# Where the projections stand in an attention pipeline of slots, and which PSUM bank the values use

**Profiler page.** How to read it: one execution, slowest core, us unless ns; L and a number is a source line. 1 busy time by engine, 2 the same in 40 slices (tenths; PEclk the granted TensorE clock), 3 DMA queues, 4 the chain that set the end, 5 groups by cost and what they waited for, 6 DMA issues and landing times.

```text
span 2390.4 us, 50624 instructions
## 1 busy us (share of the span) xinstructions
PE 2196.2 (92%) x14352; PEld 1956.1 (82%) x14352; DVE 2023.7 (85%) x4936; ACT 1719.8 (72%) x3651; POOL 1596.6 (67%) x1608
## 2 busy tenths in 40 slices
PE   5999999988899999998989999999798999999978
PEld 4888888877688888887778888888786888888867
DVE  6899999985799898998479999999757999899974
ACT  2887878783488777888358787778745878777863
POOL 3777777771577777876267777777526777777742
PEclk8999999999899999999989999999998999999999
DMA  4221222221222222222022122222202222112221
GB/s 123 53 57 48 56 57 56 50 69 45 59 52 57 54 54 52 52 56 80 27 71 54 48 53 55 56 52 56 71 28 70 56 57 52 50 52 56 56 67 36
DMA packets 83626, 134.73 MB, mean 56 GB/s; under 512 B 11792, under 2 KB 29840, under 8 KB 83344
## 3 DMA queue, kind: packets, MB, share of 16 engines
q1 hardware_dynamic: 83344, 131.26, 20.7%
HBM read 59.91 MB, written 4.19 MB: 27 GB/s over the span
## 4 chain that ended last, share of the span: by engine, by line
PE 50%; issue 22%; DVE 16%; POOL 6%; ACT 4%; DMA 1%; DVEq 1%; POOLq 0%; SPq 0%; ACTq 0%
PE zp L389 18%; PE mb L389 16%; PE sc L389 10%; PE tp L448 6%; DVE e_sb L810 4%; POOL v_sb L1086 3%; DVE raw L775 3%; ACT sg L606 2%; DVE raw L774 2%; DVE wt L729 1%; POOL e_sb L1041 1%; DVE acc L831 1%; POOL sg L1022 1%; DVE zt L729 1%; DVE wqkv L794 1%
## 5 line engine op out<-in xcount | busy, mean ns | idle before, releaser
L1041 POOL TENSOR_TENSOR e_sb<-e_sb,sg 128x128 f32<-128x128 f32 (+7 forms) x512 | 707.6, 1382 | 191.2 <-ACT e_sb L612 188.8
L389 PE MATMUL sc<-qk 128*128 128x512 f32 (+2 forms) x2304 | 557.6, 369 | 15.9 <-DVE neg_max L816 9.3
L389 PE MATMUL zp<-wt,v_sb 128*128 128x256 f32 x3840 | 515.6, 288 | 18.6 <-DVE acc L831 16.7
L389 PEld LDWEIGHTS zp<-wt,v_sb 128*128 128x128 f32 x3840 | 495.4, 195 | 39.1 <-issue 23.8
L729 DVE TENSOR_TENSOR wt<-tp,wt 128x512 fp32r<-128x512 f32 (+3 forms) x768 | 400.7, 549 | 61.0 <-ACT wt L589 55.9
L612 ACT ACTIVATE e_sb<-e_sb,neg_max 128x128 f32<-128x128 f32 (+7 forms) x512 | 397.7, 777 | 56.4 <-DVE neg_max L816 55.9
L810 DVE CUSTOM_DVE_ANT_0 e_sb<-sc,sg 128x128 f32<-128x128 f32 (+7 forms) x512 | 384.2, 750 | 62.5 <-POOL sg L1022 59.6
L389 PEld LDWEIGHTS sc<-qk 128*128 128x128 f32 x2304 | 378.3, 191 | 69.2 <-DVE neg_max L816 11.5
L606 ACT ACTIVATE sg<-sc 128x128 bf16<-128x128 f32 (+7 forms) x512 | 335.1, 654 | 102.4 <-PE sc L389 102.0
L589 ACT ACTIVATE wt<-tp 128x512 fp32r<-128x512 f32 (+3 forms) x768 | 346.8, 487 | 85.9 <-PE tp L448 77.7
L389 PE MATMUL mb<-xt,wqkv 128*128 128x512 f32 x1440 | 381.9, 401 | 19.3 <-DVE raw L775 14.2
(11 more groups left out here) (75 smaller groups left out, 2850.3 us busy)
## 6 DMA issues: line engine op xcount, KB each, us to landing
swp<-raw SPq DMA_DIRECT2D x512, 128.0 KB, 2.3
w_stage<-w_attn SPq DMA_DIRECT2D x136, 256.0 KB, 3.1
e_sb<-x SPq DMA_DIRECT2D x5, 1024.0 KB, 5.3
bias_sb<-biases SPq DMA_DIRECT2D x34, 130.0 KB, 2.1
acc<-x SPq DMA_DIRECT2D x4, 1024.0 KB, 5.4
out<-acc SPq DMA_DIRECT2D x8, 512.0 KB, 3.6
swp<-w_gu SPq DMA_DIRECT2D x8, 352.0 KB, 3.3
raw<-w_gu SPq DMA_DIRECT2D x8, 352.0 KB, 5.0
```

What stands on the lines that cost most here:

```text
L389: last = nc.tensor.matmul(dst, stat[a], mov[c], start=start and n == 0, stop=stop and n == 2, skip_group_check=not check)
L1041: nc.gpsimd.tensor_tensor(e, e, sg_tile(tile), ALU.mult).then_inc(w_ready, 1)
```

**Old kernel.**

| what | before |
| --- | --- |
| median of 3 | 2394.9 us (2393.06 to 2395.13) |
| the profiled execution, its own time | 2392.14 us |
| its span in the profile | 2390.4 us |
| mean granted TensorE clock | 0.978 |
| PE busy | 2196.2 us, 92% |
| DVE busy | 2023.7 us, 85% |
| ACT busy | 1719.8 us, 72% |
| POOL busy | 1596.6 us, 67% |

**Computes.**

```python
q = rotary(ln(x) @ W_Q + b_Q); k = rotary(ln(x) @ W_K + b_K); v = ln(x) @ W_V + b_V
scores = where(causal, q @ k.T / sqrt(128), 0)
sgn = sign(scores)
attn_w = sgn * exp(sgn * scores - max(abs(scores)))
attn = attn_w / (sum(abs(attn_w)) + 1e-6)
x = x + (attn @ v) @ W_O + b_O
x = x + down(silu(gate(ln(x))) * up(ln(x)))     # 704 hidden, integer weights with scales
```

**Modification.** With slots counted modulo 8, the four q and k projections of the next head move from slots 0, 2, 4, 5 to 7 (of the head before), 1, 3, 5. The two value units of a head move from 6, 7 to 6 and 0, and they are written to the upper half of a score bank that no score tile uses at that time, in place of `mb`; the scores of tiles 4 and 5, which use those halves next, wait for the values' reader. The low part of the values is taken three slots after their projection in place of two, and behind the low part of z, on ScalarE as well the high part of z comes first. The weight chunks are split in slots 9, 11, 14, 20 in place of 9, 13, 18, 20. The amount of work is the same.

```diff
-PJ_SLOTS, VP_SLOTS = (0, 2, 4, 5), (6, 7)
+VP_SLOTS = (0, 6)
-W_SPLIT_SLOTS = (9, 13, 18, 20)
+W_SPLIT_SLOTS = (9, 11, 14, 20)
...
 def pj_at(slot, last):
-    if slot < 0 or slot % TILES not in PJ_SLOTS or (last and slot >= SLOTS - TILES):
+    at = slot + 1
+    if at < 0 or at % 2 or (last and at >= SLOTS - TILES):
         return None
-    head, c = slot // TILES + 1, PJ_SLOTS.index(slot % TILES)
+    head, c = at // TILES + 1, at % TILES // 2
...
+        def v_bank(slot):
+            return sc[:, 1 if slot % TILES == 0 else 0, 512:1024]
...
-            def project_v(n, ring, unit, bank=None):
-                if bank is None:
-                    wait_bank()
-                    bank = mb
+            def project_v(n, ring, unit, bank):
...
                 last.then_inc(vp_ready, 1)
-                bank_user[0] = (vraw_ready, n + 1)
-            def scores(tile, it):
+            def scores(tile, it, last=False):
                 head, i = tile // TILES, tile % TILES
+                vp = vp_at(TILES * head + (0 if i == 5 else -2), last)
+                if i in (4, 5) and vp:
+                    pe.wait_ge(vraw_ready, it * ITER_VP + vp[0] + 1)
...
+                project_qk(b * BATCH_PJ + 4, 0, 1, 0)
                 for s in range(FIRST_SLOT):
...
             def slot(s, it, last):        # ScalarE
+                if s % 2 == 0 and s >= 4 and not (last and s - 4 >= SLOTS):
+                    z_high((s - 4) // 2, it)
                 vp = vp_at(s - 2, last)
                 if vp:
                     n, pair, unit = vp
                     v_high(it * ITER_VP + n, pair % 2, unit)
-                if s % 2 == 0 and s >= 4 and not (last and s - 4 >= SLOTS):
-                    z_high((s - 4) // 2, it)
...
                     maxima(s + 1, it)         # VectorE
-                vp = vp_at(s - 2, last)
+                if projected_out:
+                    z_low((s - 4) // 2, it)
+                vp = vp_at(s - 3, last)
                 if vp:
                     n, pair, unit = vp
                     v_low(it * ITER_VP + n, pair % 2, unit)
-                if projected_out:
-                    z_low((s - 4) // 2, it)
...
-                    v_bias(it * ITER_VP + n, pair % 2)
+                    v_bias(it * ITER_VP + n, pair % 2, v_bank(s - 1))
```

More of the change, by code:

```diff
@@ L481, in slot @@
                 if not (last and s + 2 >= SLOTS):
-                    scores(s + 2, it)
+                    scores(s + 2, it, last)
                 if s % 2 == 0 and s >= 4 and not (last and s - 4 >= SLOTS):
@@ L491, in slot @@
                         pe.wait_ge(ws_lo, it * ITER_WS + W_CHUNKS * (pair + 1) - 1 + WS_RING)
-                    project_v(it * ITER_VP + n, pair % 2, unit)
+                    project_v(it * ITER_VP + n, pair % 2, unit, v_bank(s))
                 if pj:
@@ L558, in _ @@
                     it = b * ITERS + g
-                    bank_user[0] = (parts_done, it * ITER_PJ + pj_at(FIRST_SLOT - 1, False)[0] + 1)
+                    bank_user[0] = (parts_done, it * ITER_PJ + pj_at(FIRST_SLOT - 2, False)[0] + 1)
                     for s in range(FIRST_SLOT, FIRST_SLOT + SLOTS):
@@ L776, in rotate_parts, with v_bias @@
                     .then_inc(parts_done, 1)
-            def v_bias(n, ring, bank=None):
+            def v_bias(n, ring, bank):
                 dve.wait_ge(vp_ready, n + 1)
                 dve.wait_ge(v_lo, n + 1)
-                bank = mb if bank is None else bank
                 for j in range(2):
```

**Effect.** Slower: a run takes 4.8% more time than it did.

The change made the kernel slower: 2511.2 us (2506.7 to 2515.2, median of 4) against 2395.0 us in the same comparison, a ratio of 1.0485 with a 95% interval of 1.0463 to 1.0506, so about 116 us.

A forecast was written before the change was run, and what follows sets the result against it. TensorE was taken to set the time in the attention stretches, VectorE close behind, with only TensorE's idle time to win. Sum: -34 at `mb`, -5 at z, +26 in slots 2 to 4, so -13 us, about 2382 us, range 2355 to 2410.

The forecast's parts named there:

- The queue at `mb` goes: At bank `mb`: TensorE's waits, 27.6 us behind rotary products and 6.8 us behind the values' bias, nearly all leave, -34 us.
- The values' subtraction no longer stands ahead of z, minus 5 us: At the low part of z: a 1.09 us subtraction leaves one slot of eight, -5 us of 45.6 us waits.
- Slots 2 to 4 return 26 us: In slots 2 to 4 VectorE becomes the later engine; half to two thirds of what is freed returns, +26 us.
- the rotary pair and the split of `wo`: VectorE's pair, about 1.5 us, falls on slots 2 and 4, once in two heads on `wo`'s split (cast 1.45 us).
- The way to slower: Slots 2 to 4 cost over 0.7 us per head, 45 us against 34, ending near 2406 us; slower 0.32.

**Why the prediction was wrong.**

The prediction was 2382 us with a range of 2355 to 2410, and the time was 2511. Three steps failed: a term entered as a gain had the wrong sign, the term of what comes back was much too small, and the moved weight splits were put at nothing.

**Main cause.** VectorE's work was moved out of slots where it had slack into slots where it has none. (For the first move below VectorE's idle time shows this, for the second it is read from the cost.) Two moves make up the loss of 4.85 points (hundredths of the time before). The low part of the values was taken three slots after their projection in place of two, so in slots 1 and 3 (modulo 8) in place of 0 and 2: with this line alone taken back the kernel took 2434.7 us in place of 2511.2, 3.0 points. And the weight splits went from slots 9, 13, 18, 20 to 9, 11, 14, 20: that line alone, put into the kernel before, took it to 2446.8 us, 2.4 points. The values' new slots and banks gave back 0.8 points. With the splits in 9, 11, 14, 20 and the low part in slots 0 and 2, the projections at every second slot cost nothing that can be told from zero (2434.7 against 2430.2 us); with splits in 9, 13, 14, 20 they cost 36 us (2455.4 against 2419.2), and the low part one slot later 32.5 (2487.9 against 2455.4). So the shares hold beside the splits that the change has; beside the old split slots the new projections were not tried.

**"The queue at `mb` goes": right, but not as time won.** The prediction took 34 us off. TensorE's waits of 27.6 us for the rotary products at `mb` are gone from the list after. The 6.8 us for the values' bias were no part of that queue: they stand at the start of a batch entry, before its first value products, and grew there to 20.7, five waits of up to 4.5 us. TensorE's value products come once in every odd slot and mark the time. When only the projections' slots differ, 25 us are gained between those of slots 5 and 7, and 22 come back in the other stretches. Taking a wait from TensorE won time only where the next thing that it waits for was ready earlier too, and that also comes from VectorE.

**"The values' subtraction no longer stands ahead of z, minus 5 us": the wrong sign, and the step that failed most.** This is the subtraction that makes the low part of the values. In the kernel before the two of a head stood in slots 0 and 1, and the prediction counted that slot 0 loses one, and not that slot 3 gets one. Slot 0 had little to give: of TensorE's 45.6 us of waits for z before, 3.4 lie between the value products of slot 7 and slot 1. After the change, slots 0 and 2 are where VectorE is idle for 70 of the 75.8 us in which it waits for the projection; with the subtractions in slots 0 and 2 that idle time is 1.3 us in all. In slot 3 a subtraction, 0.91 us in the head looked at, stands ahead of z and of the accumulation, and in seven of sixteen heads also ahead of a split. In place of the 5 us forecast as won, one slot later cost 76.5 us.

**"Slots 2 to 4 return 26 us": the right place, the wrong size.** The stretch from the value products of slot 3 to those of slot 5 grew by 115 us, from 487 to 602, four times the term of 26, and the other three stretches together by 6. The prediction had named the rotary pair and the split of `wo` (the output projection's weights). They are there, at about half of the term: in a kernel with the new projections but with the values' low part in slots 0 and 2 and the split of slot 11 in 13, this stretch took 503 us, 15 more than before, of which 12 stand in heads 3, 7, 11 and 15, where the rotary pair meets the split of `wo` (7.57 to 8.32 us). The cast of `wo` itself became faster, 417 ns against 1454. In those four heads, which have neither of the two new splits, the whole change even won 0.3 us a head. What the prediction had put at nothing, without a reason, were the new splits in slots 11 and 14: alone on the kernel before they cost 56 us.

**Seventeen us stand in one head in sixteen.** In the last head of a batch entry VectorE also prepares the weights of the feed-forward part. In all seven kernels with a split in slot 14 one of these instructions takes 2.83 us in place of 0.88, and TensorE waits behind it. In all 28 cases it began 0.19 us after the start of a multiplication of GpSimd that takes 2.27 us, and ended 0.75 us after that one's end. From slot 5 to slot 7 this head took 8.20 us before and 11.26 after, and with the next stretch it lost 17 us over the four batch entries.

**The costs do not add.** Over the heads 2, 4, ... 14, where a split can stand in slot 3, the stretch from slot 3 to 5 takes 7.04 us in the mean with neither the values' low part nor the split there, 7.69 with the split, 7.58 with the low part, and 9.50 with both (all with the new projections). That part of it is slack that is used up once is argued. Another part is that the instructions become longer: in the twelfth head the split's cast and subtraction take 0.64 and 1.14 us with the low part elsewhere and 1.39 and 1.52 with it, beside GpSimd's multiplication and addition. The traces of the eight kernels show what lengthens the cast. 342 casts met no GpSimd instruction and took 0.41 to 0.43 us. 514 began while GpSimd multiplied `e_sb`; none of them ended before the multiplication did, and the 440 that had over 0.2 us of it ahead ended 0.28 to 0.29 us after it and took 0.48 to 1.70 us. The Trainium skill, "SBUF — State Buffer", section "SBUF: two separate sides", says that VectorE, in a two-port mode or with two inputs from SBUF, and GpSimd lock one port pair between them, for a whole instruction, while the other blocks. The traces agree for the cast by these numbers. No run took GpSimd's work away, so how much of the kernel's time the lengthening costs is not shown.

**TensorE's clock took a part that I had not counted.** The granted clock fell from 0.978 to 0.959 of full speed on average. The clock's record has 105 us of the span at half speed (1.2 GHz) before and 206 us after, and with the values' low part taken back 126 us. The same matmuls kept TensorE busy 40.5 us longer, and 9.3 us longer with the low part taken back. One case, at the edge of the loop over four heads: TensorE had stood idle from 329.1 us for 2.71 us, the record has half speed from 330.8 to 337.7 us, and the next three groups ran slowly, six score products in 2.91 us against about 1.65 elsewhere:

```profile
331.82 1.32 PE L452 MATMUL tp<-id_sb,e_sb 128*128 128x128 f32 x5 [2.71 <-issue]
332.79 2.91 PE L394 MATMUL sc<-qk 128*128 128x512 f32 x6
335.50 2.56 PE L394 MATMUL zp<-wt,v_sb 128*128 128x256 f32 x12
```

```profile
core 0: us, PE busy (x) PEld busy (x) DVE busy (x) ACT busy (x) POOL busy (x), PEclk, DMA share, GB/s
331.80:338.00 6.20, 6.18 (x24) 5.61 (x25) 3.40 (x8) 1.79 (x3) 2.40 (x3) 0.53 0.02 6
```

In this window the granted clock was 0.53. That the longer waits as a whole brought the clock down, and that it made them dearer, is argued from such cases and from the sums above; no run held the clock. "TensorE: Matmul & The Clock Gate" of the Trainium skill, section "HAM oscillation — how this bites in real kernels", tells of a kernel in which waits for DMA in mid-kernel brought the slower clock back each time. The trace agrees in the case shown, after an idle time of 2.71 us that was no wait for DMA.

**The way to slower.** The prediction gave it 32% and 2406 us, with 0.7 us a head for slots 2 to 4. (Its words make that the excess over what `mb` gave; its sum, 45 us against 34, takes it as the whole.) Measured from slot 3 to 5 were 1.8 us a head (115 over 64). That VectorE is late for z and for the accumulation was right. What makes it late was mostly not what the prediction named: the values' low part and the new splits, and not the rotary pair and `wo`.

**What to carry to other kernels.**

When two engines are both near 90% busy and meet in every slot, cost a schedule change slot by slot for both, and enter every instruction that changes its slot, in the slot it leaves and in the one it enters. Two small reorderings cost 76 and 56 us here, and the large one that the change was about next to nothing beside them. Look for the idle holes of the second engine and keep its movable work there: work of about 0.9 us that stood in front of a wait cost 1.2 us a head (76 over 64) one slot later. Two additions must be tried together, for their costs need not add. Look at the last head too: 17 us of the loss stand in one head in sixteen.

**What the runs showed of the hardware that was not expected.**

The same cast of 128x512 float32 from SBUF to SBUF on VectorE took between 0.41 and 1.70 us. The 342 casts that met no GpSimd instruction took 0.41 to 0.43 us; those that began during GpSimd's multiplication of `e_sb`, with over 0.2 us of it to go, all ended 0.28 to 0.29 us after it. So the moment of the start decides: the cast of `wo` in slot 20 took 1454 ns in the mean before and 417 ns after, with no change to it but what stands around it. In the heads with a split in slot 11 a chunk's cast and subtraction took 2.7 us in the mean; in slot 9 it was 1.1 us. The rotary pair, which reads PSUM and one tile in SBUF, took 0.73 to 0.75 us each time in every kernel, whatever GpSimd did.
